# Routed first layer: tiles of 256 places instead of 128, with the work around the tiles rearranged

## The diff under test

- A tile has 256 places (`TW`), two groups of 128 rows (`TH` = 2). `NT` is 23, `NG` = 46 groups, all computed. POOL makes two gathers a tile into a ring of `RX` = 3 tiles.
- `pe_turn_rows` makes four transposes. `pe_up0` makes 12 products of 256 columns in two halves `u`. `pe_down0` makes, for each of the 8 pairs of group and hidden block, one product of 256 columns (the high part of the hidden numbers with high and low weights side by side) and one of 128 (its low part with the high weights).
- ScalarE adds the bias and takes relu in one instruction of 256 columns out of PSUM (`act_hidden`, four a tile, with the bias column's address in a register). VectorE makes the high part (a cast), the low part (a subtraction), each on 512 numbers and twice a tile (`dve_parts0`), and adds the two halves of the result out of PSUM (`dve_result0`).
- Front: VectorE normalises the second half of the tokens (`dve_normal0`) and makes all four low parts (`dve_rows_low`) before it counts; POOL does neither. ScalarE builds the last 8 of the 32 one-hot rows in two instructions each. POOL makes 16 position gathers first instead of 4, and none among the tiles. SP loads `xrow` first, in two transfers.
- SP's loads: `xT` moves ahead of the tile loop, `l1f_w` is cut in four, `ctok` moves behind layer 1.
- `pe_comb_turn` (16 transposes) and its four copies move behind the last tile.
- Layer 1 is woven differently: TensorE makes the four feed-forward products of the chunk before between the layer-norm products of this one, and VectorE runs `dve_normed` ahead of the update with the feed-forward result.

```diff
+TW = 256
+TH = TW // 128
+NT = (PICKS * T + E * (TW - 1)) // TW
+NG = TH * NT
...
         def pool_layer0(pool, link):
-            for h in range(2):
...
             for v in range(EARLY):
                 pool_gather(pool, v)
-            for c in range(NCH):
-                bs = slice(c * BC, (c + 1) * BC)
-                pool.wait_ge(s_hi, c + 1)
-                pool.tensor_tensor(xh16[:, bs, 1, :], xtok[:, bs, :], xh16[:, bs, 0, :], SUB).then_inc(s_lo, 1)
             pool.wait_ge(s_rows, 16 * NCH)
             pool.wait_ge(R0["dve_step"], DVE_SLOTS)
             for i in range(NT):
-                if i >= RX and i % 2 == 0:
-                    pool.wait_ge(M0["xT_ps"], i - RX + 2)
...
-                if i >= RX and i % 3 == 0:
-                    pool_gather(pool, EARLY + i // 3 - 2)
...
+                if i >= RX:
+                    pool.wait_ge(M0["xT_ps"], i - RX + 1)
+                for h in range(TH):
+                    g = TH * i + h
+                    pool.indirect_dma_start(out=xg16[:, i % RX, h, :, :].rearrange("p r n -> p (r n)"), out_offset=None, in_=xrows_d,
+                                            in_offset=bass.IndirectOffsetOnAxis(ap=gidx[:, g:g + 1], axis=0)).then_inc(s_xg[i % RX], 16)
...
         def pe_up0(te, i, at):
...
+            for u in range(2):
+                if i >= 2:
+                    te.wait_ge(M0["act"], 2 * (i - 2) + u + 1)
+                for f in (2 * u, 2 * u + 1):
+                    for n, (a, b) in enumerate(PARTS):
+                        mm = te.matmul(hidden_ps(i, u)[:, f % 2, :], w_flat[:, bass.ds(at + (2 * F * a + f * 128), 128)],
+                                       xt16[:, i % RT, b, :], start=(n == 0), stop=(n == 2))
+                mm.then_inc(M0["up"], 1)
...
+                    whole = (result_ps(i)[:, h, :, :], hid16[:, i % RH, 0, f, hs_], both[:, :, w2])
+                    first = (result_ps(i)[:, h, 0, :], hid16[:, i % RH, 1, f, hs_], both[:, 0, w2])
...
+        def act_hidden(act, i, u, at):
+            act.wait_ge(M0["up"], 2 * i + u + 1)
+            if i >= RF:
+                act.wait_ge(M0["lo"], 2 * (i - RF) + u + 1)
+            for f in (2 * u, 2 * u + 1):
+                ins_ = act.activation(hid32[:, i % RF, f, :], hidden_ps(i, u)[:, f % 2, :], ACT.Relu,
+                                      bias=wcols[:, bass.ds(at + (COL_AT["l0x_b1"][0] + f), 1)], scale=1 / W_UP)
+            ins_.then_inc(M0["act"], 1)
...
+        def dve_parts0(dve, i, u):
+            dve.wait_ge(M0["act"], 2 * i + u + 1)
...
+            dve.tensor_copy(hid16[:, i % RH, 0, fs, :], hid32[:, i % RF, fs, :]).then_inc(M0["hi"], 1)
+            dve.wait_ge(M0["hi"], 2 * i + u + 1)
+            dve.tensor_tensor(hid16[:, i % RH, 1, fs, :], hid32[:, i % RF, fs, :], hid16[:, i % RH, 0, fs, :],
+                              SUB).then_inc(M0["lo"], 1)
+
+        def dve_result0(dve, i):
+            dve.wait_ge(M0["down"], i + 1)
...
+            dve.tensor_reduce(y32[:, i % RY, :, :], result_ps(i).rearrange("p h r d -> p h d r"), AX, ADD).then_inc(M0["y"], 1)
...
         def pe_layer1(te):
...
             for c in range(NCH + 1):
                 if c < NCH:
                     pe_moe_out(te, c)
-                    if c:
-                        te.wait_ge(s_norm, c)
+                if c:
+                    te.wait_ge(s_norm, c)
+                    up(c - 1, 0)
+                if c < NCH:
                     pe_cen(te, 1, c, bank(6))
                 if c:
+                    up(c - 1, 1)
+                if c < NCH:
+                    pe_var(te, 1, c, bank(7))
+                if c:
                     k = c - 1
+                    up(k, 2)
+                    up(k, 3)
...
         def dve_layer1(dve, link):
...
                     dve_acc(dve, link, c)
                     dve_moe_out(dve, c)
+                    dve_normed(dve, 1, c, bank(6))
                 if c:
                     k = c - 1
                     dve.wait_ge(F1["o16"], c)
                     dve.scalar_tensor_tensor(xT[:, cs(k)], o16[:, k % 2, :], gt[:, 1:2], xT[:, cs(k)], MUL, ADD).then_inc(s_x, 1)
-                if c < NCH:
-                    dve_normed(dve, 1, c, bank(6))
...
-        EARLY = 4
+        EARLY = 16
...
+            for h in range(2):
+                load("const", xT[:, h * 1024:(h + 1) * 1024], "xT", h * 1024)
+            for i in range(NT):
+                sp.wait_ge(M0["y"], i + 1)
...
+                if i in (8, 11, 14, 17):
+                    at = (i - 8) // 3 * 512
+                    load("later", l1f_w[:, at:at + 512], "l1f_w", at)
+            sp.wait_ge(s_x, 2 * NCH)
+            sp.dma_start(vx4[:, :, :, 0:HD2], ins["ctok"]).then_inc(s_load["later"], 16)
```

More of the change, by code:

```diff
@@ L123, in tok @@
             return slice(b * S, (b + 1) * S)
-        LOADS = {"route": 2, "ctx": 3, "cols": 1, "const": 3, "early": 4, "later": 2, "l3": 3}
-        LOADS.update({"%s%d" % (k, h): 2 for k in ("xrow", "cT") for h in range(2)})
+        LOADS = {"route": 2, "ctx": 3, "cols": 1, "const": 4, "early": 4, "later": 5, "l3": 3}
+        LOADS.update({"%s%d" % (k, h): 1 for k in ("xrow", "cT") for h in range(2)})
         LOADS.update({"experts%d" % j: 8 if stop > 5 else 4 for j in range(E // 2)})
@@ L174, in flamingo_kernel @@
         R0 = sems("route0", "dve_step pe_step act_step")
-        M0 = sems("experts", "w_hi w16 xT_ps xT up t act lo down y")
+        M0 = sems("experts", "w_hi w16 xT_ps xT up hi act lo down y")
         F1 = sems("ffn1", "up act down o16")
@@ L343, in tile_numbers @@
         def tile_numbers(eng_type, ap, top_value):
[L344 to L349, removed]
-        def pool_layer0(pool, link):
-            for h in range(2):
[L354 to L357, removed]
+            return nc.values_load_multi_w_load_instructions(
+                ap[0:1, 0:NT], engines=[eng_type], min_val=0, max_val=top_value,
+                skip_runtime_bounds_check_because="VectorE made it as a minimum with the last expert's number")[1]
+        def pool_layer0(pool, link):
+            pool.wait_ge(R0["act_step"], ACT_RSTD + 1)
+            link(pool.tensor_tensor(nb0[:, 0:8], mv[:, 0:8, 0], rs0[:, 0:8], MUL))
+            pool.tensor_scalar(nb0[:, 0:8], nb0[:, 0:8], -1.0, None, MUL).then_inc(s_set, 1)
             pool.wait_ge(s_idx, 16)
@@ new lines, in pe_down0 @@
+            for h in range(TH):
+                hs_ = slice(h * 128, (h + 1) * 128)
+                for f in range(FT):
+                    if h == 0 and f % 2 == 0:
+                        te.wait_ge(M0["lo"], 2 * i + f // 2 + 1)
+                    w2 = slice(F + f * D, F + (f + 1) * D)
+                    whole = (result_ps(i)[:, h, :, :], hid16[:, i % RH, 0, f, hs_], both[:, :, w2])
+                    first = (result_ps(i)[:, h, 0, :], hid16[:, i % RH, 1, f, hs_], both[:, 0, w2])
+                    if f == 0:
+                        te.matmul(*whole, start=True, stop=False)
+                        mm = te.matmul(*first, start=False, stop=False)
+                    else:
+                        te.matmul(*first, start=False, stop=False)
+                        mm = te.matmul(*whole, start=False, stop=(f == FT - 1))
@@ new lines, in act_layer0 @@
+            act_w_hi(act, 1)
+            act.wait_ge(R0["dve_step"], DVE_PLACE)
+            first = PICKS * B - ACT_ROWS
+            for k in range(ACT_ROWS):
+                ins_ = act.activation(square16[:, k, :], iota16, ACT.Square, scale=-1.0, bias=row_f[:, first + k:first + k + 1])
+            link(ins_)
+            for k in range(ACT_ROWS):
+                b = (first + k) % B
+                act.activation(row_of[:, first + k, :], square16[:, k, :], ACT.Relu, scale=tokneg[:, b:b + 1],
+                               bias=tokid[:, b:b + 1]).then_inc(R0["act_step"], 1)
```

309 lines of the change are left out of this document (143 added, 166 removed).

## The program it belongs to

```
x = x + jnp.tanh(g_xattn[0]) * _L0_xattn_ref(_layernorm(x), ctx, Wg, bg, W1, b1, W2, b2)
x = x + jnp.tanh(g_ffn[0])   * _L0_ffn_ref(_layernorm(x), w1, b1, w2, b2)
... six more layers
```

## Where the time went without the edit

| | us |
|---|---|
| median of 3 runs | 845.22 |
| lowest, highest | 845.13, 852.66 |
| profiled execution, its own time | 845.83 |
| its span on the core | 844.0 |
| PE busy | 711.4 (84%) |
| DVE, ACT, POOL busy | 539.5, 512.0, 328.1 |

### One profiled run, no edit

How to read it: one execution, slowest core, us unless ns; L and a number is a source line. 1 busy time by engine, 2 the same in 40 slices (tenths; PEclk the granted TensorE clock), 3 DMA queues, 4 the chain that set the end, 5 groups by cost and what they waited for, 6 DMA issues and landing times.

```text
span 844.0 us, 14219 instructions
## 1 busy us (share of the span) xinstructions
PE 711.4 (84%) x5197; PEld 468.2 (55%) x5205; DVE 539.5 (64%) x974; ACT 512.0 (61%) x1047; POOL 328.1 (39%) x307
## 2 busy tenths in 40 slices
PE   3376979758686899899987999998899999888967
PEld 3155757523333555545547956664688877656622
DVE  3974544433236887568886658886797335766677
ACT  5243533313363777634565387765788578999866
POOL 4174541378108888877740000005994004000000
PEclk9998998867996999999998999998999999999998
DMA  7623382121001111111110000033000000000001
GB/s 242 207 55 97 115 93 53 41 54 47 0 0 30 30 31 34 48 50 47 44 32 1 2 1 1 1 121 132 1 1 2 1 1 1 1 1 1 1 0 50
DMA packets 23699, 35.21 MB, mean 42 GB/s; under 512 B 5208, under 2 KB 13792, under 8 KB 23376
## 3 DMA queue, kind: packets, MB, share of 16 engines
q1 hardware_dynamic: 17264, 21.25, 8.7%
q0 software_dynamic: 6368, 13.05, 6.2%
HBM read 29.63 MB, written 4.65 MB: 41 GB/s over the span
## 4 chain that ended last, share of the span: by engine, by line
PE 63%; ACT 13%; DVE 12%; POOL 4%; issue 4%; DMA 3%; SPq 0%; ACTq 0%; DVEq 0%; POOLq 0%
PE ps L1128 7%; PE ps L420 4%; PE ps L410 4%; PE ps L1334 3%; PE ps L1371 3%; PE ps L711 3%; PE ps L1840 3%; PE ps L2104 2%; PE ps L1791 2%; PE ps L1362 2%; DMA big<-normed_rows,pe 2%; POOL pe L1267 2%; PE ps L203 2%; PE ps L207 2%; PE ps L816 2%
## 5 line engine op out<-in xcount | busy, mean ns | idle before, releaser
L1267 POOL DMA_INDIRECT pe<-in_rpe,idx x128 | 132.7, 1036 | 36.8 <-issue 34.8
L370 POOL DMA_INDIRECT big<-normed_rows,pe x39 | 39.7, 1018 | 60.1 <-PE ps L397 33.6
L614 DVE SCALAR_TENSOR_TENSOR big<-ps,wcols 128x512 f32<-128x512 f32 x39 | 26.9, 690 | 54.1 <-PE ps L410 54.1
L513 ACT ACTIVATE big<-big 128x512 f16<-128x512 f32 x39 | 24.6, 630 | 56.7 <-DVE big L614 56.6
L1128 PE MATMUL ps<-nT,l1f_w 128*128 128x512 f32 x128 | 58.1, 592 | 0.0
L1730 POOL TENSOR_SCALAR big<-big,wcols 128x256 f32<-128x256 f32 x1 | 1.2, 1201 | 132.4 <-DMA big<-in_l3f_w 132.4
L1005 ACT ACTIVATE big<-ps 128x1024 f32<-128x1024 f32 x32 | 32.7, 1022 | 26.4 <-PE ps L813 26.3
L420 PE MATMUL ps<-big 128*128 x468 | 44.9, 229 | 2.5 <-ACT big L485 2.1
L410 PE MATMUL ps<-big 128*128 128x128 f16 x468 | 46.1, 236 | 0.1
L1474 ACT ACTIVATE big<-ps,small 128x128 f32<-128x128 f32 x128 | 34.7, 383 | 17.5 <-PE ps L1362 17.5
L382 POOL DMA_INDIRECT pe<-tile_results,pe x32 | 30.5, 953 | 32.5 <-DMA tile_results<-big 23.0
(11 more groups left out here) (411 smaller groups left out, 1931.4 us busy)
## 6 DMA issues: line engine op xcount, KB each, us to landing
pe<-in_l2f_w SPq DMA_DIRECT2D x16, 256.0 KB, 6.4
tile_results<-big SPq DMA_DIRECT2D x19, 128.0 KB, 1.9
big<-in_l0x_w SPq DMA_DIRECT2D x8, 256.0 KB, 5.6
pe<-in_rpe,idx POOLq DMA_INDIRECT x128
pe<-in_xrow SPq DMA_DIRECT2D x4, 256.0 KB, 3.9
cT<-in_cT SPq DMA_DIRECT2D x4, 256.0 KB, 5.6
normed_rows<-pe SPq DMA_DIRECT2D x4, 256.0 KB, 2.4
nT<-in_l0x_w SPq DMA_DIRECT2D x4, 256.0 KB, 3.6
```

Of the source, the lines that this page charges most:

```text
L370: pool.indirect_dma_start(out=xg16[:, i % RX, :, :].rearrange("p r n -> p (r n)"), out_offset=None, in_=xrows_d, in_offset=bass.IndirectOf ...
L1267: pool.indirect_dma_start(out=pe[:, v * D:(v + 1) * D], out_offset=None, in_=ins["rpe"], in_offset=bass.IndirectOffsetOnAxis(ap=idx[:, v:v ...
```

## A guess before measuring

TensorE was taken to bound the tiles, with two transfer stalls beside it. Front -1.4, tiles -30.4, return +2.1 and layer 1 0 sum to -29.7 us: 815.5 us from the median of 845.22, range 803 to 829.

## Timing with the edit

The kernel now needs 3.0% less time.

The changed kernel takes 819.29 us (median of 10 runs, 814.88 to 824.28); the kernel before, on the same chip, 845.31 (839.86 to 853.03). The ratio is 0.9697, 95% interval 0.9656 to 0.9738. Predicted were 815.5 us, 803 to 829. The profiled execution took 813.73 us with a span of 811.8 and is the fastest of the changed kernel; the medians of this text are of the runs, the stretches of profiled executions. So the gain is 26.0 us between the medians, less than the 29.7 forecast, and 32.2 between the two spans that the table splits. No trace shows where a slower run of the changed kernel spends the difference; their mean granted clock is lower (0.944 to 0.946 at 822 to 825 us, 0.954 in the profiled one).

The account below looks back on a forecast made before the run.

Parts of the forecast that it names:

- Front, -1.4: Start to first product: earlier loads and less work before the gathers, now waiting for six gathers; 46.3 against 47.71 us.
- The price of a tile, 3.29 us: Tiles: TensorE's 20 products of 256 columns at 2.18 us plus 12 short ones at 1.11; range 2.83 to 3.49.
- VectorE's lag of 3 us in the first six tiles: Tiles: VectorE also splits six experts' weights, 23 us against TensorE's 5.0 + 5 x 3.29; lag about 3 (0 to 4).
- The stalls go in any case: Tiles: moving the loads of `xT`, `l1f_w` and `ctok` removes the stalls, part of 16 us beyond 39 tiles.
- The stage's forecast of 79.6: All tiles, to the turning of the mixing weights: 79.6 us against 110.03, a gain of 30.4.
- Return, +2.1: Between tiles and layer 1: 16 transposes and a copy behind the last tile delay ScalarE's key copy, +2.1 us.
- Layer 1, 0: Layer 1: -3.8 us in the first chunk, +1.4 in each middle chunk, +1.0 in the last; range -6 to +3.
- the 2.1 us step: Layer 1, middle chunks: after TensorE stands some 3.7 us, this step costs 4.1 us at the lower clock level.
- Gathers as the bound: Tiles: VectorE's casts slow POOL's row gathers, which set the stage from 1.34 us each; 827.5 at 1.6; chance 0.17.
- VectorE as the bound: Tiles: casts at 0.68 us make VectorE 3.4 a tile, with more lag; +4 to +8, 821 us; chance 0.12.
- Layer 1 with its clock up: Layer 1: TensorE keeps its clock, since its stand is cut in two by a product; 809 us; chance 0.15.
- POOL and VectorE taking turns: Tiles: VectorE's instructions also wait for running gathers, 5.4 us a tile, +44, 860 us; chance 0.03.

Follow-up runs that it names:

- experiments 1 and 2: Changed kernel with up products narrowed (821.57 us) or down products regrouped (816.29); then narrowed with more address computations (819.59, 822.86), and the kernel before without any (831.76).
- the two combined runs: Changed kernel with weighing one step ahead, `l1f_w` behind layer 1, four constant copies in the last four tiles: 796.95 us; with all splittings ahead too: 799.01.
- combined_splits: Changed kernel with weighing one step ahead, `l1f_w` behind layer 1, constant copies in the last four tiles, and all splittings ahead of the first tile: 799.01 us.
- experiment 2: Narrowed changed kernel with 20 or 24 address computations a tile instead of 12: 819.59 and 822.86 us; kernel before with fixed weight addresses: 831.76 us.
- experiment 3: Changed kernel with all eight splittings of expert weights ahead of the first tile, none in the first six tiles: 819.66 us.
- weigh_ahead: Changed kernel with one VectorE line moved: in layer 1 it weighs chunk c+1 right after the expert update of chunk c: 803.35 us.

## Afterwards

### Why the prediction held, and where its steps failed

- **Front, -1.4: held** (-1.15). The first row gather started at 36.12, forecast 36.9. One gather beside the splitting took 1.96 us, which gave these 0.8 us back.
- **The price of a tile, 3.29 us: failed.** Measured 2.85. The term at fault is "for the 12 short ones I take what 12 of them take today": today's 1.11 was the address computations between them (experiments 1 and 2). The lower bound in the same paragraph, 2.83 by columns, was right. The sentence that the gain comes from one long product at 0.109 for two short ones at 0.0925 names the wrong reason: with narrow products the gain stays. The cheaper place comes from 12 computations for 256 places in place of 32. The sign that the forecast named for itself, tiles 3.2 to 3.4 apart, did not appear.
- **VectorE's lag of 3 us in the first six tiles: too small.** By the two combined runs the stage is 71.2 us without splittings in it and 76.9 with them, so the lag is 5.7. The forecast's own two sums, 23.2 and 5.0 + 5 x 3.29, differ by 1.7, and the 3 was taken from the range around that. Against tiles of 2.85 they differ by 4.0. Another 0.9 was left out: two tiles (80.37 to 87.02, 6.65 us) are longer by that, where VectorE, still behind, also does the arithmetic of the mixing weights (L622 to L629). The last 0.8 stays open.
- **"The stalls go in any case": in part.** Those of the earlier trace rows went; a new one of 1.4 us came with the quarters of `l1f_w`, one of which still collided with a gather.
- The stage's forecast of 79.6 held at 78.22 by luck, because errors cancel: without splittings 71.2 measured for 76.6 reckoned (-5.4), +2.7 lag, +1.3 stall. The -5.4 is itself a sum, in `combined_splits`: -8.1 for the cheaper tiles, +0.9 until tile 2 starts, and +1.8 at the end, where the forecast had the last two groups of down products at 1.6 each and no wait of 1.1 to 1.2 for VectorE ahead of each.
- **Return, +2.1: held up to the key copy.** From the end of the tiles to the key copy it is 5.04 us (124.78 to 129.82) where it was 2.85 (157.74 to 160.59), +2.19. Behind it the keys took 0.8 less than before, which was not forecast; the mean granted clock of the return is 0.92 for 0.82.
- **Layer 1, 0: too low by 2.25.** First ring 17.89 to 14.06, -3.83 for -3.8. The middle rings 13.67 to 15.96 and 13.68 to 16.11, +2.3 and +2.4 for +1.4; the last +1.36 for +1.0. The wait for the weighing and the half clock behind it came as described, but not only the 2.1 us step ran at the lower of the two levels: the two products behind it (L728, 1.91 for 1.02) did too.
- **Rivals.** Gathers as the bound: they kept to 1.07 us in the mean; only beside the splittings did they grow much, one to 1.96 in the front and five to 1.43 to 1.56 among the tiles. VectorE as the bound: in the first tiles yes. The sign named for this rival, VectorE without idle time, did appear: it stands 10.3 us ahead of its first cast, and from there on, but for gaps of at most 0.13, only the 2.1 for the two late stores. Yet from 87.02 on TensorE's 2.85 sets the pace and VectorE's 2.72 stays under it, since a cast took 0.445 us and not the 0.68 of that rival.

  "SBUF — State Buffer" of the Trainium skill, section Who interferes with whom, lets a VectorE instruction with two SBUF inputs hold up a POOL instruction that reads SBUF; the 1.97 us beside the splittings fit that, if the issue of a gather reads SBUF, which no view here shows. By the same section a cast can hold the port pair for its whole length, here 0.43 us; a dozen of the 46 gathers took 0.1 to 0.2 longer, with casts and subtractions beside them alike, so which of the two did it is not shown.

  Layer 1 with its clock up: no, the stage's mean granted clock fell from 0.78 to 0.73. POOL and VectorE taking turns: not to the extent of that rival, as no two tiles start more than 4.3 us apart, and those over 4 waited for the splitting.

### What to carry over

Before pricing an instruction from its spacing in a stream, ask what else stands in the stream: count the engine's address and register instructions for each unit of work, and look for the same group behind work without them, where it shows its own length. When a ring has one engine's wait in it, look on the chain that it waits for: work there that depends only on an earlier step can run at that earlier step. Here one moved line was worth 15 us of layer 1 (62.9 to 48.24). Of several terms with errors, check each against its own row even when the sum comes out.

### What was not expected of the hardware

- About 0.12 us of TensorE's sequencer for each weight address taken from a register, hidden as long as the products of a tile last longer (experiment 2). The spacing of the tiles in the kernels compared there and TensorE's own instruction records in the trace of before give the same figure.
- Row gathers beside VectorE's splittings of 1024 columns: 1.97 us against 0.95 alone (experiment 3).
- In `weigh_ahead` one update on VectorE (0.75 us elsewhere) took 3.15 us and ended 0.6 us after POOL's three products beside it (184.74 and 184.18). What held it up was not tested:

```profile
181.59 3.15 DVE L800 SCALAR_TENSOR_TENSOR xT<-big,gt,xT 128x512 f32<-128x512 f16 x1 [2.28 <-ACT big L785]
```

```profile
178.56 5.62 POOL L990 TENSOR_TENSOR big<-big,consts 128x1024 f16<-128x1024 f16 x3
```
